# Where the output weights are split, when their products start, and when the last group's maxima are taken, in a group-normed attention block on eight cores

## What was changed

The six pieces of the output weights are loaded, split and stored to a DRAM tensor in groups 2 to 7 (pieces at steps 25, 33, ..., 65, stored two steps later), by way of the places in `v32` of values that are already used. They are fetched from DRAM, both halves with one DMA of 768 KB, at steps 66, 72, 74, 80, 81 and 82. The early output products stand at steps 73 to 92, and up to step 88 the first of a step comes ahead of the maxima's unit. The units of the last group's maxima come at steps 78 to 84, and the last at the end of step 84, where they were at steps 77 to 84 (VectorE's part is at steps 78 to 85). The splits of groups 0, 2, 4, 6 and 8 of the output come at steps 69 to 83, where they were at 77 to 89, and those of groups 6 and 8 have their low half on GpSimd, where VectorE made it. The last channel tile of the output's halves lies in `k_flat[0]`.

```diff
+    LAST_FROM = STEPS - 2 * MT - UNITS_BEFORE
...
-    PIECE_AT |= {68: 12, 75: 13, 81: 14, 84: 15, 87: 16, 94: 17}
-    LOAD_BEFORE = {r: 3 if r > 14 else 2 for r in range(PIECES)}
-    LOAD_AT = {s - LOAD_BEFORE[r]: r for s, r in PIECE_AT.items()}
-    SECOND = (15, 17)
+    PIECE_AT |= {25 + 8 * m: 2 * NP + m for m in range(KT)}
+    LOAD_BEFORE = 2
+    ORDER = list(range(FIRST_PIECES)) + [PIECE_AT[s] for s in sorted(PIECE_AT)]
+    STORE_AFTER = 2
+    FETCH_AT = {66: 0, 72: 1, 74: 2, 80: 3, 81: 4, 82: 5}
 
     LATE_LO = (85, 88, 95)
     VALUES_BEFORE = 10
 
 
-    SPLIT_AT = {77: 0, 79: 2, 83: 4, 86: 6, 89: 8, 95: 10}
+    SPLIT_AT = {69: 0, 72: 2, 75: 4, 78: 6, 83: 8, 95: 10}
...
-    EARLY_AT = {79: ((0, 0),), 80: ((1, 0),), 81: ((0, 1),), 82: ((1, 1),), 85: ((2, 0),), 86: ((3, 0),), 87: ((0, 2),), 88: ((1, 2),),
-                89: ((0, 3),), 90: ((1, 3),), 91: ((2, 1), (3, 1)), 92: ((0, 4), (2, 2)), 93: ((1, 4), (3, 2)), 94: ((2, 3), (3, 3)), 95: ((2, 4), (3, 4))}
+    EARLY_AT = {73: ((0, 0),), 75: ((0, 1),), 77: ((1, 0),), 78: ((1, 1),), 79: ((0, 2),), 80: ((1, 2),), 83: ((0, 3),), 84: ((1, 3),), 86: ((0, 4),), 87: ((1, 4), (2, 0), (2, 1)), 88: ((3, 0), (3, 1)), 90: ((2, 2), (3, 2)), 91: ((2, 3), (3, 3)), 92: ((2, 4), (3, 4))}
+    FILL_AT = 88
     WEIGH_FIRST = (81, 89)
     END_FILL = ((EARLY_OUTS, 0), (EARLY_OUTS, 1))
-    BY_VECTOR = (6, 8)
+    BY_VECTOR = ()
...
-        wp_places = [[w_parts[s][:, part_, :] for part_ in range(2)] for s in range(2)]
-        wp_places += [[t[:, (2 * m + part_) * C:(2 * m + part_ + 1) * C] for part_ in range(2)] for t, m in ((k_flat[0], 0), (k_flat[0], 1), (q_flat[0], 0), (v_flat[0], 0))]
+        wp_rows = [w_parts[s].rearrange("p a n -> p (a n)") for s in range(2)]
+        wp_rows += [None] + [t[:, 0:2 * C] for t in (k_flat[0], q_flat[0], v_flat[0])]
+        wp_rows = [t if t is None else t.rearrange("p (a n) -> p a n", a=2) for t in wp_rows]
+        wp_rows[2] = xn[:, :, KT - 1, 0:C]
+        wp_places = [[t[:, part_, :] for part_ in range(2)] for t in wp_rows]
+
+        def staged(m):
+
+            return v32_flat[:, (2 + m // 2) * MT * P:(2 + m // 2) * MT * P + 2 * C].bitcast(F32R)
...
-        raw = [raw_weights[:], p32[:, P_SLOTS - 1, 0:KT * P], v32_flat[:, NP * MT * P:NP * MT * P + C]]
+        raw = [raw_weights[:], p32[:, P_SLOTS - 1, 0:KT * P]]
 
         def o_split(g, part_):
-            return o_parts[:, part_, g // 2, g % 2 * BANK:(g % 2 + 1) * BANK]
+            return o_half(g % 2, part_, g // 2)
+
+        def o_half(half, part_, kt):
+
+            if kt == KT - 1:
+                return k_flat[0][:, 2 * N + (2 * part_ + half) * BANK:2 * N + (2 * part_ + half + 1) * BANK]
+            return o_parts[:, part_, kt, half * BANK:(half + 1) * BANK]
...
-            ahead = s + UNITS_BEFORE
-            return ahead // MT + 1, ahead % MT
+            ahead = s + UNITS_BEFORE - (s > LAST_FROM)
+            return (ahead // MT + 1, ahead % MT) if s != LAST_FROM else (G, 0)
...
-                if r == SECOND[0]:
-                    sp.wait_ge(v_lo_done, NP)
+                wait(sp, w_lo_done, r - 1 if r <= FIRST_PIECES else made(r) - 1)
                 src = wqk[r] if r < 2 * NP else wp[:, (r - 2 * NP) * C:(r - 2 * NP + 1) * C]
                 sp.dma_start(raw[raw_slot(r)], src).then_inc(raw_in[raw_slot(r)], 16)
+
+            def store_pieces(m):
+                sp.wait_ge(w_lo_done, made(2 * NP + m))
+                sp.dma_start(wp_dram[m], f32(staged(m))).then_inc(wp_out, 16)
+
+            def fetch_pieces(m):
+
+                if m < 2:
+                    sp.wait_ge(proj_done, NPROJ - 2 + 2 * m)
+                elif m == 2:
+                    sp.wait_ge(proj_done, NPROJ)
+                elif m < KT - 1:
+                    sp.wait_ge(scores_ready, 2 * (NP - 1) * HALVES * MT)
+                else:
+                    sp.wait_ge(pv_done, (NP - 1) * HALVES * MT)
+                sp.wait_ge(wp_out, 16 * (m + 1))
+                sp.dma_start(f32(wp_rows[m]), wp_dram[m].rearrange("p (a n) -> p a n", a=2)).then_inc(wp_in[m], 16)
...
-                if s in LOAD_AT:
-                    load_piece(LOAD_AT[s])
+                if s - STORE_AFTER in PIECE_AT and PIECE_AT[s - STORE_AFTER] >= 2 * NP:
+                    store_pieces(PIECE_AT[s - STORE_AFTER] - 2 * NP)
+                if s + LOAD_BEFORE in PIECE_AT:
+                    load_piece(PIECE_AT[s + LOAD_BEFORE])
+                if s in FETCH_AT:
+                    fetch_pieces(FETCH_AT[s])
...
-                    pe.wait_ge(w_lo_done, 2 * NP + kt + 1)
+                    pe.wait_ge(wp_in[kt], 16)
...
-                if kt == 0 and out_bank(n) == PROJ:
-                    pe.wait_ge(qk_lo_done, 2 * NPROJ)
+                if kt == 0 and out_bank(n) in (PROJ, PROJ + 1):
+                    pe.wait_ge(qk_lo_done, 2 * NPROJ - 2 * (PROJ + 1 - out_bank(n)))
...
                     weigh(s - LAG)
-                if group < G:
+                early = EARLY_AT.get(s, ())
+                if s > FILL_AT and group < G and s != LAST_FROM + MT:
                     maximum_unit(group, unit, rows)
-                early = EARLY_AT.get(s, ())
                 for n, kt in early[:1]:
                     first_product(n, kt)
                     out_products(n, kt)
+                if s <= FILL_AT and group < G and s != LAST_FROM + MT:
+                    maximum_unit(group, unit, rows)
                 if s >= LAG and s not in WEIGH_FIRST:
                     weigh(s - LAG)
                 for n, kt in early[1:]:
                     first_product(n, kt)
                     out_products(n, kt)
+                if s + 1 == LAST_FROM + MT:
+                    maximum_unit(*unit_of(s + 1), rows)
...
-                    kt = r - 2 * NP
-                    if kt < 2:
-                        act.wait_ge(proj_done, NPROJ - 2 + 2 * kt)
-                    elif kt < KT - 1:
-                        act.wait_ge(scores_ready, 2 * (NP - 1) * HALVES * MT)
-                    else:
-                        act.wait_ge(pv_done, (NP - 1) * HALVES * MT)
+                    m = r - 2 * NP
+                    act.wait_ge(v_lo_done, 3 + m // 2)
+                    wait(act, wp_out, 16 * m)
...
-                if BY_DMA <= g + 1 < G and t in (JOIN_FIRST_AT, JOIN_AT):
+                if BY_DMA <= g + 1 < G - 1 and t in (JOIN_FIRST_AT, JOIN_AT):
                     join_columns(g + 1, (JOIN_FIRST_AT, JOIN_AT).index(t))
                 if g > 0 and t == RECIP_AT[g]:
                     reciprocals(g - 1)
                 if group < G:
                     unit_max(group, unit, rows)
+                if g + 1 == G - 1 and t in (JOIN_FIRST_AT, JOIN_AT):
+                    join_columns(G - 1, (JOIN_FIRST_AT, JOIN_AT).index(t))
```

More of the change, by code:

```diff
@@ L41, in f32, with build @@
     return ap.bitcast(F32)
-def build(nc, x, wqk, wv, wp, avg_in, recip_dram, out):
+def build(nc, x, wqk, wv, wp, avg_in, wp_dram, recip_dram, out):
     C, N = x.shape
@@ L174, in o_at, with made @@
             return v32[:, g // 2, g % 2 * QT:(g % 2 + 1) * QT, :].rearrange("p t d -> p (t d)")
-        raw = [raw_weights[:], p32[:, P_SLOTS - 1, 0:KT * P], v32_flat[:, NP * MT * P:NP * MT * P + C]]
+        raw = [raw_weights[:], p32[:, P_SLOTS - 1, 0:KT * P]]
         def o_split(g, part_):
-            return o_parts[:, part_, g // 2, g % 2 * BANK:(g % 2 + 1) * BANK]
+            return o_half(g % 2, part_, g // 2)
[3 more added lines that the diff above has]
+            return o_parts[:, part_, kt, half * BANK:(half + 1) * BANK]
         def raw_slot(r):
-            return r % 2 if r < FIRST_PIECES else 2 if r in SECOND else 0
+            return r % 2 if r < FIRST_PIECES else 0
         def joins_before(g):
             return g + max(0, g - BY_DMA)
+        def made(r):
+            return ORDER.index(r) + 1
         def landed(r):
-            return 1 + sum(raw_slot(m) == raw_slot(r) for m in range(r))
+            return sum(raw_slot(m) == raw_slot(r) for m in ORDER[:made(r)])
         def wait_p_lo(eng, n):
@@ L197, in piece_to @@
         def piece_to(r, part_):
-            return w_parts[r % 2][:, part_, :] if r < 2 * NP else wp_places[r - 2 * NP][part_]
+            return w_parts[r % 2][:, part_, :] if r < 2 * NP else staged(r - 2 * NP)[:, part_ * C:(part_ + 1) * C]
         def hi_place(n, i):
@@ L237, in unit_of @@
         def unit_of(s):
-            ahead = s + UNITS_BEFORE
-            return ahead // MT + 1, ahead % MT
+            ahead = s + UNITS_BEFORE - (s > LAST_FROM)
+            return (ahead // MT + 1, ahead % MT) if s != LAST_FROM else (G, 0)
         x_in = [sem(f"x_in{kt}") for kt in range(KT)]
         avg_here = sem("avg_here")
-        raw_in = [sem(f"raw_in{s}") for s in range(3)]
+        raw_in = [sem(f"raw_in{s}") for s in range(2)]
+        wp_out = sem("wp_out")
+        wp_in = [sem(f"wp_in{kt}") for kt in range(KT)]
         wv_in = [sem(f"wv_in{kt}") for kt in range(KT)]
```

(19 more changed lines are left out.)

## The computation

```python
# x: (8, 768, 32, 32) float32; Wq, Wk, Wv, Wp: (768, 768); 12 heads of 64; N = 1024 tokens
v_in = group_norm(x, groups=32, eps=1e-5)          # no affine part
q, k, v = (einsum('oc,bchw->bohw', W, v_in) for W in (Wq, Wk, Wv))   # to (8, 12, 64, 1024)
attn = softmax(einsum('bhdn,bhdm->bhnm', q, k) / sqrt(64), axis=-1)
out = einsum('bhnm,bhdm->bhdn', attn, v).reshape(8, 768, 32, 32)
return x + einsum('oc,bchw->bohw', Wp, out)
```

## Where the time went without the edit

| | before |
|---|---|
| median of 3 runs | 458.71 us (457.73 to 458.90) |
| the profiled execution's own time | 458.02 us |
| its span, slowest of 8 cores | 456.4 us (455.0 to 456.4) |
| TensorE busy | 432.7 us, 95% |
| VectorE / ScalarE / GpSimd busy | 345.0 / 287.4 / 317.6 us |
| granted TensorE clock | 1.00 on each core (0.999 on core 7) |
| DMA | 28.97 MB, HBM read 18.94 MB and written 3.19 MB |

### One profiled run, no edit

How to read it: one execution, slowest core, us unless ns; L and a number is a source line. 1 busy time by engine, 2 the same in 40 slices (tenths; PEclk the granted TensorE clock), 3 DMA queues, 4 the chain that set the end, 5 groups by cost and what they waited for, 6 DMA issues and landing times.

```text
span 456.4 us, 7675 instructions; the slowest of 8 cores (455.0 to 456.4 us)
## 1 busy us (share of the span) xinstructions
PE 432.7 (95%) x1916; PEld 352.5 (77%) x1916; DVE 345.0 (76%) x452; ACT 287.4 (63%) x525; POOL 317.6 (70%) x152
## 2 busy tenths in 40 slices
PE   0899999999999999999999999999998799999997
PEld 0679999987787877788787877878775576678875
DVE  3676233149999998999999999999999989876311
ACT  1674311137877777877787787787778688866100
POOL 0557300027888979988798978979699999998510
PEclk9999999999999999999999999999999999999999
DMA  7574000012112212212212221221222022022464
GB/s 211 174 227 108 2 0 1 0 23 59 25 26 57 48 35 49 58 25 47 60 33 51 47 60 25 48 58 30 54 49 58 2 59 70 26 59 48 161 219 149
DMA packets 26984, 28.97 MB, mean 63 GB/s; under 512 B 15288, under 2 KB 15424, under 8 KB 26944
## 3 DMA queue, kind: packets, MB, share of 16 engines
q1 hardware_dynamic: 26944, 28.49, 23.8%
HBM read 18.94 MB, written 3.19 MB: 48 GB/s over the span
## 4 chain that ended last, share of the span: by engine, by line
PE 81%; DVE 5%; DMA 4%; issue 4%; ACT 3%; SPq 1%; POOL 1%; POOLq 0%; DVEq 0%; ACTq 0%
PE psum L435 20%; PE psum L491 17%; PE psum L508 17%; PE psum L452 11%; PE psum L469 9%; PE psum L522 6%; DMA v<-in_x 2%; DMA recip_rows<-compact 1%; DVE parts L902 1%; PE psum L541 1%; DVE half_max L867 1%; ACT p L693 1%; DMA recip_all<-recip_rows 1%; ACT p_hi L695 1%; SPq L371 1%
## 5 line engine op out<-in xcount | busy, mean ns | idle before, releaser
L765 POOL TENSOR_TENSOR p_lo<-p,p_hi 128x1024 fp32r<-128x1024 f32 x93 | 223.4, 2411 | 42.7 <-ACT p_hi L695 42.5
L693 ACT ACTIVATE p<-psum 128x512 f32<-128x512 f32 x192 | 115.8, 603 | 65.0 <-PE psum L491 62.9
L867 DVE TENSOR_REDUCE half_max<-psum 128x2 f32<-128x1024 f32 x96 | 116.6, 1215 | 50.2 <-PE psum L469 49.0
L902 DVE TRANSPOSE_TENSOR_REDUCE parts<-p 128x32 f32<-128x1024 f32 x96 | 118.4, 1234 | 7.8 <-ACT p L693 6.0
L695 ACT ACTIVATE p_hi<-psum 128x512 fp32r<-128x512 f32 x192 | 116.7, 608 | 0.0
L435 PE MATMUL psum<-xn,w_parts 128*128 128x512 f32 x432 | 111.8, 391 | 0.8 <-DVE xn L853 0.8
L491 PE MATMUL psum<-q,k 128*128 128x512 f32 x384 | 106.6, 393 | 0.7 <-ACT p_hi L695 0.3
L435 PEld LDWEIGHTS psum<-xn,w_parts 128*128 128x128 f32 x432 | 81.3, 189 | 18.3 <-issue 1.2
L491 PEld LDWEIGHTS psum<-q,k 128*128 128x128 f32 x384 | 70.7, 188 | 20.9 <-issue 7.2
L469 PE MATMUL psum<-k,q 128*128 128x512 f32 (+1 forms) x192 | 59.6, 402 | 5.0 <-DVE half_max L867 4.7
L508 PE MATMUL psum<-p_hi,v_parts 128*128 128x512 f32 x192 | 64.2, 395 | 0.0
(11 more groups left out here) (84 smaller groups left out, 423.4 us busy)
## 6 DMA issues: line engine op xcount, KB each, us to landing
raw_weights<-in_wqk SPq DMA_DIRECT2D x10, 384.0 KB, 3.3
v<-in_x SPq DMA_DIRECT2D x6, 512.0 KB, 9.6
k<-k SPq DMA_DIRECT2D x24, 128.0 KB, 2.3
q<-q SPq DMA_DIRECT2D x24, 128.0 KB, 2.3
recip_all<-recip_rows SPq DMA_DIRECT2D x24, 128.0 KB, 3.0
p<-in_x SPq DMA_DIRECT2D x12, 256.0 KB, 4.5
out<-p SPq DMA_DIRECT2D x12, 256.0 KB, 4.5
v<-in_wv SPq DMA_DIRECT2D x6, 384.0 KB, 3.7
```

The source lines that it names most:

```text
L693: act.activation(p32[:, s % P_SLOTS, place], psum[:, SCORES + i, :], ACT.Exp, scale=SCALE).then_inc(exp_done, 1)
L765: pool.tensor_tensor(p_lo[:, s % SPLITS, :], p32[:, s % P_SLOTS, :], f32(p_hi[:, s % SPLITS, :]), ALU.subtract).then_inc(p_lo_done, 1)
L867: dve.tensor_reduce(half_max[:, :, u // 2, u % 2], banks, AX.X, ALU.max, negate=True).then_inc(max_done, 1)
L902: dve.tensor_reduce(parts[:, t, :], p32[:, s % P_SLOTS, :].rearrange("p (c j) -> p c j", j=SQUARE), AX.X, ALU.add, apply_transpose=True).t ...
```

## Forecast, written ahead of the run

Other engines were taken to pace TensorE from about step 73 to 95, its 5.6 us idle capping the gain. 4.6 - 1.3 - 0.8 = 2.5 us, from 458.7 to 456.2 us, range 453.4 to 460.2 us.

## On the chip

New time over old: 1.0019, so close to no change.

| | before | after |
|---|---|---|
| median (17 runs each) | 458.56 us | 459.62 us |
| ratio to before | | 1.0019, interval 1.0011 to 1.0028 |
| the profiled execution | 458.02 us | 459.62 us |
| its slowest core, range of 8 | 456.4 us (455.0 to 456.4) | 458.1 us (454.6 to 458.1) |
| TensorE busy, slowest core | 432.7 us | 434.2 us |

The kernel became slower by 0.2%, with an interval that leaves "no change" out. The best core after (454.6 us) is faster than the best before (455.0 us), but the cores lie further apart, and the metric is the slowest.

A forecast was written before the change was run, and what follows sets the result against it.

The forecast's parts named there:

- What bounds the stretch: other engines than TensorE, 5.6 us idle between 340 and 400 us.: Steps 73 to 95: without projection chunks, other engines pace TensorE; its 5.6 us idle is the most the change can gain.
- 4.6 us regained by filling and by freeing GpSimd.: Late stretch: four more early products before step 85 fill 2.8 us, GpSimd's low halves come less late; 4.6 us regained.
- 1.3 us lost at the end, in steps 89 and 93 to 95 without filler.: There ScalarE's exponentials take 2.4 us a step, TensorE's matmuls 1.8; of 2.4 us possible new idle time, 1.3 counted.
- 0.8 us lost in groups 2 to 7.: Groups 2 to 7: GpSimd, at 86% busy, takes 1.8 us more per group; 0.8 us lost.
- No new lost time in steps 80 to 87.: VectorE's maxima and sums stay and still pace steps 73 to 85; no loss was counted there.
- the sum 4.6 - 1.3 - 0.8: Regained time less losses at the end and in groups 2 to 7: 2.5 us gain, from 458.7 to 456.2 us.
- The strongest way to the other side, GpSimd late in the middle and DMA traffic delaying the small transfers that open a group.: Six groups lose 0.7 us each beyond the count, plus 2.4 us at the end: about 461.5 us; slower had chance 0.21.

## Looking back

### Why the prediction was wrong

The forecast was 456.2 us, faster, in a range of 453.4 to 460.2 us. Measured were 459.62 us against 458.56 us, slower by 0.2% (ratio 1.0019, interval 1.0011 to 1.0028): inside the range, on the other side.

**The main cause.** TensorE's lost time (the length of a stretch less 0.2275 us for each matmul in it) moved and did not go. The early output products were put where TensorE waited for VectorE (steps 72 to 79), which gave 4.1 us back, but 2.2 us of new lost time came in steps 80 to 87, for which the forecast had nothing, and 1.4 us in steps 88 to 95, from which products had been taken. In steps 72 to 95 it fell only from 10.2 to 9.8 us, and the mean spans of the cores were 455.8 us before and 455.9 us after. The 0.2% on the slower side come on top: about one core in six had a drop of TensorE's clock and a span 2.4 us longer, and the metric is the slowest of eight. With GpSimd's scaling of one group's output a step later no core of 140 had a drop, and the kernel was level with the one before (0.9997, interval 0.9987 to 1.0006). So the drops are worth some 1.0 us (1.0019 less 0.9997 of the kernel before's time); twelve of fifteen runs of the change had one and took 459.2 to 460.6 us, and the other three took 457.7 to 458.5 us.

That better places were there is shown by one more kernel: with the late products spread over steps 86 to 95 as well, it took 455.68 us where the kernel beside it without the spreading took 458.61 us (0.9938 of the kernel before, interval 0.9926 to 0.9950). These 2.9 us are no part of what the forecast missed, as it had priced the steps without products at 1.3 us; they show that this price need not be paid.

- *What bounds the stretch: other engines than TensorE, 5.6 us idle between 340 and 400 us.* Right in what bounds it: VectorE is busy 25.3 of the 25.9 us of steps 72 to 79 before, and 23.5 of 24.0 us after. The size was too small, and with it the ceiling of 5.6 us for the gain: the 221 matmuls of that stretch at 0.2275 us are 50.3 of its 60 us, so 9.7 us were lost there, more than the idle time shows.
- *4.6 us regained by filling and by freeing GpSimd.* Steps 72 to 79 gave 4.1 us back, all of it by what was moved, which the early pieces made possible: with only the weight pieces made earlier, and products, output splits and maxima as before, these steps lost 6.1 us, as in the kernel before. Freeing GpSimd and ScalarE gave its gain later, 1.5 us in steps 80 to 95, and that kernel's cores were 1.4 us shorter in the mean than before. Products, splits and maxima, moved as they were, gave nothing beyond it.
- *1.3 us lost at the end, in steps 89 and 93 to 95 without filler.* The size of this term was right: steps 88 to 95 lost 1.4 us more than before. It could have been avoided: freed of the pieces and with products in every step, this stretch loses 1.2 us, after 1.9 us before and 3.3 us with the change.
- *0.8 us lost in groups 2 to 7.* 0.3 us were.
- *No new lost time in steps 80 to 87.* This is the step that failed in the sum 4.6 - 1.3 - 0.8. The forecast said that VectorE still paces steps 73 to 85, but let the whole gain ahead of step 80 stand. VectorE's work did not become less, it came later: 21.1 us busy in steps 80 to 87 before, 23.2 us after. These steps lost 4.5 us where they had lost 2.3 us. TensorE's waits for VectorE in them rose from 0.7 to 1.2 us, and those for GpSimd, ScalarE and the small DMAs from nothing to 0.9 us. Step 84 alone loses 0.8 us, where the last unit of the maxima stands right behind the one before it; with the maxima put back this went to zero and steps 72 to 79 lost 1.3 us more. GpSimd's late low halves are only some 0.3 us of the 2.2 us: without them these steps lost 4.2 us. How the rest divides between products and output splits stays open, as no kernel moved one without the other. The sum by measured terms is 4.1 - 1.4 - 0.3 - 2.2 = 0.2 us, where 2.5 us were forecast.
- *Nothing was said of the clock.* GpSimd reached the scaling of group 8's output before its reciprocals had landed (0.8 to 3.0 us of waiting), which made the low halves of step 80 late. 21 of 120 cores had a mean clock of about 0.995 and spans of 458.0 us, the other cores 455.6 us. That this wait brings the drops is likely and not shown: they went when the scaling was moved, but the change as it was did not run beside that kernel, and in one execution the core with the longest wait (3.04 us) kept its clock where one with 2.72 us lost it.
- *The strongest way to the other side, GpSimd late in the middle and DMA traffic delaying the small transfers that open a group.* Wrong place: only 0.3 us were lost ahead of step 72. Small transfers were late at step 80, where the steps ahead had become shorter (8.8 us for steps 77 to 79, after 10.7 us). The negated maxima of that group cost TensorE 0.5 us there; with the last group's maxima put back, and steps 77 to 79 at 10.6 us again, that went to zero. The reciprocals were ready 3.8 us ahead of step 80, after 5.7 us, and their way through DRAM took 7.9 to 10.0 us, after 8.1 to 8.8 us. With the fourth fetch held back until they had landed, GpSimd's wait on four cores was 0.7 to 1.5 us, after 0.9 to 2.7 us; whether the fetch is to blame stays open. So does what decides on which cores the stall is followed by a drop.

### What to carry to other kernels

There is only so much independent work that can fill gaps: before it is moved to the widest gaps, see what paces the steps that it leaves, and keep one piece in each of them, since a gap inside a step opens as soon as its filler is gone. When a stretch gets shorter, look at every transfer that had time to spare in it. On several cores the metric is the slowest: count how many cores a rare stall hits, and not only what it costs.

### What the runs showed of the hardware

The granted clock fell to 0.50 in the middle of a stretch that has TensorE at work in every 2 us, without a wait longer than 1.0 us: 2.5 us of work in 4 us, then a mean clock of 0.85, 0.50 and 0.80 in three stretches of 2 us (the first of them in the 4 us). Cores with such a drop had spans 2.4 us longer (458.0 against 455.6 us). The Trainium skill, page "TensorE: Matmul & The Clock Gate", section "Part 1: The HAM clock gate", states the two levels, 1.2 and 2.4 GHz, and the trace agrees: the lowest clock it grants is 0.50. A stall of this size does not decide it: on core 5 of the same execution the wait for GpSimd was 1.11 us and TensorE was busy 2.3 us in the same 4 us, and the clock stayed at 1.00. With the kernel before, 3 of 44 cores had a drop too on one chip, two of them in one execution, and none of 128 on another, so such drops do not need the change.

The reciprocals of group 8 go to DRAM with a DMA of 4 KB and come back with two broadcasts of 128 KB. The store landed after 2.1 to 2.7 us on the eight cores, where it took 1.5 to 1.6 us before; why, no run here shows. The two broadcasts took 3.5 us in the mean before and after, with a fetch of 768 KB right behind them after and a load of 384 KB before, but 2.7 to 4.7 us from core to core. The Trainium skill, page "DMA: Bandwidth & Descriptors", section "Latency and other measured facts", has the access to HBM become slower under load; no run here shows it by itself.
